# Attention and experts of a vision kernel: first layer norm ahead of the loop, experts gated ahead of their last layer and summed in a PSUM bank

## The chip, the cores and the metric

The kernel runs on one core of one Trainium2 chip. The metric is the device time of one execution in microseconds. Five engines take part: PE (TensorE, matmul), DVE (VectorE), ACT (ScalarE), POOL (GpSimd) and SP (SyncE, which here only issues DMAs). Each runs its own instruction list in order; they meet by semaphores. All data is f32.

## The reference, cut to what matters

For 128 images of 64 x 64 pixels: a Fourier neural operator with four layers makes a 64 x 64 token map `x` of each image (not touched here). Then, per image, with `T` = `D` = 64:

```
xn  = layernorm(x)                       # over the 64 channels
d   = shift(xn) - xn                     # one token back
r, k, v, w, a, g = projections of xn + d * x_mix[i]
o   = delta-rule recurrence over the tokens, normed, gated, @ W_o
h   = x + o
y   = layernorm(h)
gate = softmax(y @ gW + gb);  top 2 of 4, softmax over these, zero elsewhere
out = h + shared_mlp(y)
    + sum_e gate[e] * (relu(relu(y @ eW1[e] + eb1[e]) @ eW2[e] + eb2[e]) @ eW3[e] + eb3[e])
```

## The kernel before, in words

Four Fourier layers and a last image phase (`f`, lines 903 to 912 on PE, 1420 and 1429 on ACT, 1827 on DVE) fill some nine tenths of the time. In the last image phase SP loads one field of two images ahead of ACT's Gelu (L631) and, in four parts between these loads, the small weights of the attention and the experts (L653). Each of these weight loads raises `s_weights`, for which all engines wait before the attention. Then SP moves the tokens from `tok` to `stats_ax` (L640, semaphore `s_ax`); `ax` is a view of `stats_ax` with 64 x 64 columns, in which two images stand on the two halves of the partitions.

The attention loop has `TURNS` = 4 turns. A turn takes 2 x `GROUP` = 16 image pairs as two tiles `l` = 0, 1 of 128 partitions x 512 columns (`BANK`). Tile `l` owns the four PSUM banks `4 * l` to `4 * l + 3`, and slots in the SBUF area `arena` whose names are given out again and again (`SLOTS`). The order of the work is written out by hand: `PE_STEPS`, `ACT_STEPS` and `DVE_STEPS` list what each engine does in a turn, each step for tile 0 and then for tile 1. Every step raises its engine's step semaphore by one (`mark`), and `wait_ge(*step(name, turn, l))` waits until that step is done. At the head of a turn DVE waits until all three engines have done the turn before.

The steps that the change touches, with their lines:

- First layer norm. DVE copies the tile from `ax` (`x`, L1860). PE multiplies by `half_mean` (`mean1`, L925). DVE subtracts (`centred1`). ACT squares (L1448). PE: `var1`, L929. ACT: Ln (L1452), Exp with scale -0.5 (L1456), which gives the reciprocal root. DVE multiplies: `xn`. Then `delta0` (L1873, the first token of each image), `delta`, and six mixes (L1880 to L1895), each followed by a projection on PE (`pr` at L933, `pk` at L938, and so on; at L957 and L962 two matmuls run in the two halves of the rows). All `tensor_tensor` instructions of DVE have line 1841, that of the helper `tt`.
- Residual: `res` adds `x` and the output of `wo`.
- Second layer norm, then `logits` (L1173), the shared layers `s1` (L1177), `hs` (L1589), `s2a`, `s2b`, `ha` (L1593), `hb` (L1597), `s3` (L1190, L1191) into bank 3. DVE adds bias and residual in `res_s` (L2083), which frees bank 3.
- Gates: some 20 small DVE steps from `lg` to `tgate`, with ACT's `gexp` (L1601) and `topexp` (L1613) in between; PE turns the result (`gate_turn`, L1209), ACT copies it (`gate_rows`, L1621).
- Experts, e = 0 to 3: `e1a`, `e1b` (first layer for either image half, banks 0 and 1; L1195, L1199 for e = 0), `ea`, `eb` (ACT Relu, L1605 and L1609 for e = 0), `e2` (L1204/L1205, L1233/L1234, L1258/L1259, L1283/L1284; bank 3), `ec` (ACT Relu to `expert2`), `spread` (L1215, L1240, L1265, L1290: the gates of one expert spread over all rows, bank 2), `e3` (L1220, L1245, L1270, L1295; bank 0), `eo` (ACT, bias added, to `expert_out`; L1625, L1641, L1657, L1673), `w` (DVE, gate x `expert_out`) and `y` (DVE, added to `sum`).
- Out: PE turns `sum` (`out_turn`, L1300), ACT copies it (`out_rows`, L1677), SP stores it (L666).

Of the kernel before, what the change touches and what calls it, by code (L numbers as in the profile page):

```python
# [101 lines left out]
PE_STEPS = """mean1 var1 pr pk pv pw1 pa1 pg1a pg1b pw2 pvt pa2 pg2 w_turn kk_sum decay_sum p_nt p_n p_mt p_ab p_ak p_mv  # L102
q1_m x1_m t1_m q2_m x2_m t2_m q3_m x3_m t3_m q4_m x4_m t4_m q5_m t5_m u_m o_m mean2 bonus_m var2 wo mean3 var3
logits s1 s2a s2b s3 e1a0 e1b0 e2_0 gate_turn spread0 e3_0 e1a1 e1b1 e2_1 spread1 e3_1 e1a2 e1b2 e2_2 spread2 e3_2
e1a3 e1b3 e2_3 spread3 e3_3 out_turn""".split()
ACT_STEPS = """square1 ln1 rs1 r k0 v tw kk_sq ta ga gb sw vt sa g wT kk_ln kk_rs grow shrink grow_before neg_mv
Q1 Q2 Q3 Q4 Q5 U o square2 ln2 rs2 square3 ln3 rs3 hs ha hb gexp ea0 eb0 topexp
ec0 gate_rows eo0 ea1 eb1 ec1 eo1 ea2 eb2 ec2 eo2 ea3 eb3 ec3 eo3 out_rows""".split()
DVE_STEPS = """x centred1 xn delta0 delta m_r m_k m_v m_w m_a m_g ga_s gb_s log_decay a kkr ka kp kk_floor before_decay
kk b bd kd rd kkd NT n0 X0 xt0 XT0 MT AB AK  # L110
N1 X1 XT1 N2 X2 XT2 N3 X3 XT3 N4 X4 XT4 N5 XT5 rk centred2 on gn bonus o2 o3 res
centred3 y res_s lg gmax gsub gsum grec gate gt ge gd gm gc rank sel tmax tsub tsel tsum trec tgate
w0 y0 w1 y1 w2 y2 w3 y3""".split()
# [2159 lines left out]
```

## Time and profile before

| what | value |
| --- | --- |
| median of 3 runs (lowest, highest) | 7513.01 us (7508.83, 7516.77) |
| profiled execution, its own time | 7525.12 us |
| its span | 7523.2 us |
| PE busy | 5966.5 us, 79% |
| DVE busy | 5038.2 us, 67% |
| ACT busy | 4478.9 us, 60% |
| DMA queue q1, share of 16 engines | 74.9% |
| attention loop, from the first copy of `x` to the end | 6754.3 to 7523.2 us |

"Busy" is the time in which an engine runs instructions; an engine can be idle and still set the end by its answer's delay. The timeline merges neighbouring instructions of one line into a row, whose second number is the time from the first one's start to the last one's end and whose "x" is the count. A matmul of 128 x 512 f32 is two instructions, so that a step with two tiles has four. PEld is the loading of weights, beside the matmuls. The granted clock of PE is given as a share of its full speed.

### The profile page before, as it was taken

Reading aid. Unit: us, or ns where it says so; the run is one execution under the profiler, and the core shown is the slowest. Engines: PE = TensorE matmul, PEld = TensorE weight load, DVE = VectorE, ACT = ScalarE, POOL = GpSimd, SP = SyncE. Lnnn points to the kernel's source line nnn. Section 1 sums busy time; section 2 is a strip of 40 time slices with the busy share of each in tenths; the row PEclk is TensorE's granted clock in tenths of the full one; section 3 lists DMA queues with packets and bytes.
Section 4 is the critical chain, followed back from the end, with each engine's and each line's share of the span. In section 5 each row is a group of like instructions: output and inputs, shape, how many; then the busy total and the mean of one; then the engine's idle time right before and its main releaser. Section 6 shows DMA issues by size and latency. Waiting matters only on the chain.

```text
span 7523.2 us, 324467 instructions
## 1 busy us (share of the span) xinstructions
PE 5966.5 (79%) x141357; PEld 3713.8 (49%) x141357; DVE 5038.2 (67%) x7560; ACT 4478.9 (60%) x4373; POOL 523.1 (7%) x271
## 2 busy tenths in 40 slices
PE   5699978856888778757888788658888788877777
PEld 3577744345666533355666434456665222224444
DVE  3377789955888799846888799648888322224444
ACT  2266655534777655445777655437777899974444
POOL 3300000032000000040000000230000000000000
PEclk8899999988999999979999999879999999998888
DMA  7577789998999999898999999899999544430000
GB/s 195 178 273 275 275 307 315 312 301 313 386 385 380 351 317 313 287 337 335 382 383 388 328 313 314 288 318 378 380 382 379 189 158 157 157 113 5 4 4 4
DMA packets 483675, 2042.48 MB, mean 271 GB/s; under 512 B 64912, under 2 KB 262416, under 8 KB 380176
## 3 DMA queue, kind: packets, MB, share of 16 engines
q1 hardware_dynamic: 483472, 2039.61, 74.9%
q8 instruction: 147, 2.41, 0.1%
q14 instruction: 56, 0.46, 0.0%
HBM read 1261.45 MB, written 775.95 MB: 271 GB/s over the span
## 4 chain that ended last, share of the span: by engine, by line
PE 48%; DMA 22%; ACT 11%; issue 11%; DVE 6%; POOL 2%; ACTq 1%; SPq 1%; DVEq 0%; POOLq 0%
DMA arena<-field 14%; PE ps L732 10%; PE ps L716 8%; PE ps L832 7%; DMA tok<-spectra 7%; PE ps L825 6%; PE ps L903 3%; ACT arena L1399 3%; DVE arena L1707 3%; PE ps L849 3%; ACT arena L1420 3%; ACT arena L1429 2%; PE ps L814 2%; PE ps L912 2%; ACT arena L1312 2%
## 5 line engine op out<-in xcount | busy, mean ns | idle before, releaser
L1399 ACT ACTIVATE arena<-ps,small 128x1024 f32<-128x1024 f32 x1024 | 1081.8, 1107 | 573.3 <-PE ps L832 522.9
L1319 ACT ACTIVATE arena<-arena,norm 128x1024 f32<-128x1024 f32 x784 | 909.4, 1232 | 739.5 <-DMA arena<-field 715.2
L1772 DVE BATCH_NORM_STATS2 stats_ax<-arena 128x6 f32<-128x512 f32 x2048 | 1261.4, 677 | 128.4 <-ACT arena L1399 122.0
L1312 ACT ACTIVATE arena<-arena,norm 128x1024 f32<-128x1024 f32 x768 | 909.6, 1234 | 461.9 <-DMA arena<-field 461.7
L832 PEld LDWEIGHTS ps<-cst,arena 32*64 32x64 f32 x65536 | 796.6, 133 | 452.2 <-issue 400.5
L825 PE MATMUL ps<-arena,pw 64*64 64x512 f32 x6144 | 810.2, 633 | 246.8 <-ACT arena L1399 242.2
L1693 DVE STREAM_TRANSPOSE arena<-arena 128x1024 f32<-128x1024 f32 x784 | 905.9, 1224 | 38.4 <-ACT arena L1319 38.4
L832 PE MATMUL ps<-cst,arena 32*64 32x64 f32 x65536 | 845.1, 235 | 50.3 <-issue 50.3
L716 PE MATMUL ps<-arena,cst 64*32 64x512 f32 x6272 | 598.6, 593 | 312.2 <-DVE arena L1707 312.2
L732 PE MATMUL ps<-arena,cst 32*32 32x256 f32 x25088 | 760.1, 383 | 51.9 <-issue 28.5
L1782 DVE COPY arena<-ps 128x512 f32<-128x512 f32 x1024 | 634.1, 679 | 144.8 <-PE ps L861 144.6
L416 DVE COPY arena<-ps 128x512 f32<-128x512 f32 x768 | 477.4, 683 | 327.7 <-PE ps L849 327.5
L732 PEld LDWEIGHTS ps<-arena,cst 32*32 32x32 f32 x25088 | 471.0, 105 | 407.6 <-issue 287.0
L1429 ACT ACTIVATE arena<-ps,fc1b 128x1024 f32<-128x1024 f32 x512 | 542.0, 1114 | 88.2 <-PE ps L903 88.1
L1827 DVE STREAM_TRANSPOSE f_r<-ps 128x512 f32<-128x512 f32 x256 | 183.5, 717 | 593.9 <-PE ps L912 593.9
L849 PE MATMUL ps<-cst,arena 64*64 64x128 f32 x16384 | 518.3, 276 | 48.7 <-DMA arena<-products 47.7
L861 PE MATMUL ps<-cst,arena 128*128 128x128 f32 x4096 | 513.9, 279 | 9.1 <-DVE arena L416 4.1
L903 PE MATMUL ps<-arena,fc 64*128 64x512 f32 x2048 | 516.2, 623 | 5.9 <-issue 5.9
L1707 DVE STREAM_TRANSPOSE arena<-ps 128x1024 f32<-128x1024 f32 x392 | 467.0, 1230 | 70.9 <-PE ps L732 70.9
L716 PEld LDWEIGHTS ps<-arena,cst 64*32 64x32 f32 x6272 | 191.4, 105 | 636.4 <-issue 618.7
L849 PEld LDWEIGHTS ps<-cst,arena 64*64 64x64 f32 x16384 | 459.8, 135 | 70.0 <-issue 50.7
L825 PEld LDWEIGHTS ps<-arena,pw 64*64 64x64 f32 x6144 | 208.7, 136 | 544.9 <-issue 544.5
(347 smaller groups left out, 6188.9 us busy)
## 6 DMA issues: line engine op xcount, KB each, us to landing
arena<-field SPq DMA_DIRECT2D x448, 2048.0 KB, 9.4
field<-arena SPq DMA_DIRECT2D x256, 2048.0 KB, 12.4
products<-arena SPq DMA_DIRECT2D x128, 1024.0 KB, 8.9
arena<-products SPq DMA_DIRECT2D x256, 512.0 KB, 12.6
spectra<-arena SPq DMA_DIRECT2D x192, 512.0 KB, 4.0
tok<-spectra SPq DMA_DIRECT2D x96, 1024.0 KB, 12.2
arena<-in_wr SPq DMA_DIRECT2D x32, 512.0 KB, 10.6
arena<-in_wi SPq DMA_DIRECT2D x32, 512.0 KB, 12.3
```

What stands on the lines that cost most here:

```text
L716: mm = pe.matmul(ps[32 * j:32 * j + 32, 4 + b, :], cs["row_fwd"][HALF[b], o:o + 32], a_g[HALF[b], 1024 * ch + 512 * r:1024 * ch + 512 * r ...
L732: mm = pe.matmul(ps[32 * j:32 * j + 32, 2 * ch + q // 2, 256 * (q % 2):256 * (q % 2) + 256], cs["col_fwd"][32 * g:32 * g + 32, 32 * wh:32 ...
L825: pe.matmul(ps[HALF[b ^ (r % 2 * now)], 4 + r, :], pw[HALF[of], 0, 64 * of:64 * of + 64], c_y[buf][HALF[of], n * BANK:(n + 1) * BANK], sta ...
L832: mm = pe.matmul(ps[HALF[b ^ (r % 2 * now)], 4 + r, k * 64:k * 64 + 64], c_gt[buf][32 * r:32 * r + 32, o + 64 * b:o + 64 * b + 64], cs["co ...
L849: mm = pe.matmul(ps[HALF[b], 2 * g + j // 4, j % 4 * 128:j % 4 * 128 + 128], c_of[buf][HALF[g], o:o + 64], cs["row_inv"][HALF[g]], start=T ...
L903: pe.matmul(ps[:, 2 * (n % 3) + b, :], fc1[HALF[b], :], f_x[buf][HALF[b], px:px + BANK], start=True, stop=True).then_inc(f_hid[b].sem, 1)
L1312: act.activation(v, v, func, bias=norm[:, 1:2], scale=norm[:, 0:1]).then_inc(s_h.sem, 1)
L1319: act.activation(a_x[buf][:, cols], a_y[buf][:, cols], func, bias=norm[:, 1:2], scale=norm[:, 0:1]).then_inc(a_h.sem, 1)
L1399: act.activation(c_o[1 - buf][:, o:o + 2 * BANK], ps[:, bank:bank + 2, :].rearrange("p a b -> p (a b)"), ACT.Identity, bias=layer_bias).th ...
L1693: dve.transpose(dst, a_x[buf][:, 1024 * q:1024 * q + 1024]).then_inc(a_t1.sem, 1)
L1707: dve.transpose(dst, src).then_inc(a_t2.sem, 1)
L1772: dve.bn_stats(stats[:, 8 - 8 * buf + n, :], c_o[1 - buf][:, n * BANK:(n + 1) * BANK]).then_inc(c_bn.sem, 1)
```

## The change

What it does:

1. The first layer norm of all `GROUPS` = 8 tiles is computed between the landing of the tokens and the loop, step by step over all eight (eight banks of PSUM, one a tile), with semaphores of its own. Its result stays in `xn_all`, which is the memory of `tok`. The loop reads `xn_all` and `ax` at an address that depends on the turn; the steps `x`, `mean1`, `centred1`, `square1`, `var1`, `ln1`, `rs1` and `xn` go from the lists.
2. `lg` waits for `logits`; `res_s` stands at the end of the turn.
3. `ec` (in `expert2`) is multiplied by the spread gate into `weighted` or `expert_out` in turn, and `e3` multiplies that and accumulates in bank 3 on top of `s3`. The bias of the last layer comes in by `bias3`, four matmuls a tile of the gates' rows with `gb3`, a 32 x 4 x 128 table of `eb3`. The steps `eo` and `y` go. `e2` writes bank 0, not 3.
4. The orders `eb`, `ea` and `gate_rows`, `ec0` are swapped, and `e3` of an expert comes after `e1` of the next.
5. A memset of `gb3` on POOL and eight small loads into it on SP, ahead of the first field load of the last image phase.

The diff, cut to its core (PE and ACT for one expert, the others alike):

```diff
+        gb3 = sb("gb3", [32, 4, 128])
+        xn_all = tok.rearrange("p w q t -> p (w q t)")
+        n_centred, n_square = area(0, GROUPS * BANK, GROUPS * BANK)
+        group = lambda ap, i: ap[:, i * BANK:(i + 1) * BANK]
 # SP, after the Fourier layers
+            gate_bias = [(gb3[8 * c + 4 * b:8 * c + 4 * b + 4, c, 64 * b:64 * b + 64], bias3) for c in range(4) for b in range(2)]
+            for dst, src in gate_bias:
+                sp.dma_start(dst, src, allow_slow_non_contiguous=True).then_inc(s_weights.sem, 16)
 # PE, ahead of the loop
+            for i in range(GROUPS):
+                pe.matmul(ps[:, i, :], cs["half_mean"], group(ax, i), start=True, stop=True).then_inc(p_mean.sem, 1)
+            for i in range(GROUPS):
+                pe.wait_ge(*p_square.at(i))
+                pe.matmul(ps[:, i, :], cs["half_mean"], group(n_square, i), start=True, stop=True).then_inc(p_var.sem, 1)
 # ACT, ahead of the loop
+            for i in range(GROUPS):
+                act.wait_ge(*p_centred.at(i))
+                act.activation(group(n_square, i), group(n_centred, i), ACT.Square).then_inc(p_square.sem, 1)
+            for i in range(GROUPS):
+                act.wait_ge(*p_var.at(i))
+                act.activation(group(n_square, i), ps[:, i, :], ACT.Ln, bias=eps[:, 0:1]).then_inc(p_log.sem, 1)
+            for i in range(GROUPS):
+                act.wait_ge(*p_log.at(i))
+                act.activation(group(n_square, i), group(n_square, i), ACT.Exp, scale=-0.5).then_inc(p_root.sem, 1)
 # DVE, ahead of the loop
+            for i in range(GROUPS):
+                dve.wait_ge(*p_mean.at(i))
+                dve.tensor_tensor(group(n_centred, i), group(ax, i), ps[:, i, :], ALU.subtract).then_inc(p_centred.sem, 1)
+            for i in range(GROUPS):
+                dve.wait_ge(*p_root.at(i))
+                dve.tensor_tensor(group(xn_all, i), group(n_centred, i), group(n_square, i), ALU.mult).then_inc(p_xn.sem, 1)
+            dve.wait_ge(*p_xn.at(GROUPS - 1))
 # PE, the gates' bias and expert 1 (after spread0); each line below for l in range(2)
+                    for c in range(4):
+                        mm = pe.matmul(ps[:, 4 * l + 3, 128 * c:128 * c + 128], gb3[:, c, :], t["gate_rows"][0:32, 0:128], start=False, stop=False)
-                    pe.wait_ge(*step("ec0", turn, l))
-                    pe.matmul(ps[:, 4 * l + 0, :], bd['eW3_0'], t["expert2"], start=True, stop=True).then_inc(*mark("e3_0", l))
-                    pe.wait_ge(*step("eo0", turn, l))
-                    pe.matmul(ps[:, 4 * l + 0, :], up['eW1_1'][hp], t["y"][hp], start=True, stop=True).then_inc(*mark("e1a1", l))
                     pe.matmul(ps[:, 4 * l + 1, :], up['eW1_1'][hp], t["y"][hp], start=True, stop=True).then_inc(*mark("e1b1", l))
+                    pe.wait_ge(*step("ec0", turn, l))
+                    pe.matmul(ps[:, 4 * l + 0, :], up['eW1_1'][hp], t["y"][hp], start=True, stop=True).then_inc(*mark("e1a1", l))
+                    pe.wait_ge(*step("w0", turn, l))
+                    pe.matmul(ps[:, 4 * l + 3, :], bd['eW3_0'], t["weighted"], start=False, stop=False).then_inc(*mark("e3_0", l))
-                    pe.wait_ge(*step("eb1", turn, l))
+                    pe.wait_ge(*step("ea1", turn, l))
+                    (e2_1 into bank 4 * l + 0, then spread1 behind w0 as before)
 # ACT, expert 1
-                    act.activation(t["expert_out"], ps[:, 4 * l + 0, :], ACT.Identity, bias=vec['eb3_0']).then_inc(*mark("eo0", l))
+                    act.wait_ge(*step("w0", turn, l))
                     act.wait_ge(*step("e2_1", turn, l))
-                    act.activation(t["expert2"], ps[:, 4 * l + 3, :], ACT.Relu, bias=vec['eb2_1']).then_inc(*mark("ec1", l))
+                    act.activation(t["expert2"], ps[:, 4 * l + 0, :], ACT.Relu, bias=vec['eb2_1']).then_inc(*mark("ec1", l))
 # DVE, gates and experts
+                    dve.wait_ge(*step("logits", turn, l))
                     (lg)
-                    tt(t["weighted"], t["expert_out"], P(l, 2), ALU.mult).then_inc(*mark("w0", l))
-                    tt(t["sum"], t["sum"], t["weighted"], ALU.add).then_inc(*mark("y0", l))
+                    tt(t["weighted"], t["expert2"], P(l, 2), ALU.mult).then_inc(*mark("w0", l))
+                    (w1, w3 into expert_out, w2 into weighted; w2 waits for e3_0, w3 for e3_1)
+                    dve.wait_ge(*step("e3_3", turn, l))
+                    dve.scalar_tensor_tensor(out=t["sum"], in0=P(l, 3), scalar=vec['sb3'], in1=t["h"], op0=ALU.add, op1=ALU.add).then_inc(*mark("res_s", l))
```

## Rows read from the trace of the kernel before

**Rows 1.** Stretches: one turn. Busy us per engine (instructions), PE clock, DMA share, GB/s.

```profile
7137.40:7328.90 191.50, 141.70 (x1830) 89.78 (x1830) 87.01 (x172) 80.06 (x126) 0.00 (x0) 0.87 0.02 5
```

**Rows 2.** Timeline, last turn's head: start, us, what [idle before, releaser].

```profile
7328.93 0.76 DVE L1860 TENSOR_SCALAR arena<-stats_ax 128x512 f32 x2 [2.21 <-ACT arena L1677]
...
7341.32 0.29 DVE L1873 TENSOR_SCALAR arena<-arena 128x8 f32<-128x8 f32 x2
...
7343.51 3.78 PE L933 MATMUL ps<-arena,bdw 128*128 128x512 f32 x4 [6.77 <-DVE arena L1880]
...
7347.08 2.13 PE L938 MATMUL ps<-arena,bdw 128*128 128x512 f32 x4
```

**Rows 3.** Timeline, head of turn 0, from the tokens' landing.

```profile
6753.79 0.15 DVE L1836 TENSOR_SCALAR halved<-vecs 128x1 f32<-128x1 f32 x1 [10.40 <-DMA stats_ax<-tok]
...
6762.67 1.28 ACT L1456 ACT_TABLE_LOAD   x1
...
6763.97 1.15 ACT L1456 ACTIVATE arena<-arena 128x512 f32<-128x512 f32 x2
...
6765.84 0.29 DVE L1873 TENSOR_SCALAR arena<-arena 128x8 f32<-128x8 f32 x2
...
6771.60 3.15 PE L938 MATMUL ps<-arena,bdw 128*128 128x512 f32 x4
```

**Rows 4.** Timeline, gates and first expert of turn 2.

```profile
7280.75 1.26 ACT L1597 ACTIVATE arena<-ps,vecs 128x512 f32<-128x512 f32 x2
...
7282.61 1.61 DVE L2083 SCALAR_TENSOR_TENSOR arena<-ps,vecs,arena 128x512 f32<-128x512 f32 x2 [12.15 <-PE ps L1191]
...
7283.35 0.69 PE L1195 MATMUL ps<-arena,upw 64*128 64x512 f32 x1
...
7284.80 0.35 ACT L1601 ACTIVATE gates<-gates 128x32 f32<-128x32 f32 x2 [2.79 <-DVE gates L1841]
...
7288.80 0.35 ACT L1613 ACTIVATE gates<-gates 128x32 f32<-128x32 f32 x2 [1.35 <-DVE gates L1841]
...
7290.33 0.41 PE L1209 MATMUL ps<-cst,gates 128*32 128x128 f32 x2 [1.39 <-DVE gates L1841]
...
7290.97 2.05 PE L1215 MATMUL ps<-arena,cst 32*128 32x128 f32 x16 [0.23 <-ACT arena L1621]
```

**Rows 5.** Timeline, later experts of turn 2, four 64-row matmuls of turn 3.

```profile
7308.98 0.64 PE L1258 MATMUL ps<-arena,dnw 128*64 128x512 f32 x1 [0.50 <-ACT arena L1649]
...
7310.85 2.05 PE L1265 MATMUL ps<-arena,cst 32*128 32x128 f32 x16
...
7312.82 1.98 PE L1270 MATMUL ps<-arena,bdw 128*128 128x512 f32 x4
...
7325.44 1.28 DVE L1841 TENSOR_TENSOR arena<-arena 128x512 f32<-128x512 f32 x2
...
7354.29 0.69 PE L957 MATMUL ps<-arena,upw 64*128 64x512 f32 x1
...
7356.21 1.98 PE L966 MATMUL ps<-arena,bdw 128*128 128x512 f32 x4
```

**Rows 6.** Stretches: ahead of `e3_0`, `e3_0` itself, one later expert. Columns as in rows 1.

```profile
7285.30:7292.90 7.60, 4.32 (x28) 2.54 (x26) 4.63 (x31) 4.08 (x10) 0.00 (x0) 1.00 0.00 1
...
7292.90:7296.50 3.60, 3.60 (x6) 1.18 (x4) 0.63 (x1) 0.69 (x1) 0.00 (x0) 0.53 0.00 0
...
7308.98:7318.07 9.09, 8.59 (x36) 3.98 (x36) 2.58 (x4) 5.27 (x9) 0.00 (x0) 1.00 0.01 2
```

**Rows 7.** SP's waits at the last image phase's start: us in total, times, longest.

```profile
SPq L630 <- ACT arena L1420: 15.9, 2, 12.2
```

**Rows 8.** Timeline of the same stretch.

```profile
5874.70 13.17 SPq L631 DMA_DIRECT2D arena<-field  x2
...
5894.76 2.08 ACT L1420 ACTIVATE arena<-arena,norm 128x2048 f32<-128x2048 f32 x1
```

**Rows 9.** Source `L640`, small issues: duration in ns, min/median/max.

```profile
L640 SPq DMA_DIRECT2D stats_ax<-tok x16: 619/878/3825, 6565.2 to 6749.4; - x16
```

More of the change, by code:

```diff
@@ L98, in constants @@
     return out
-PE_STEPS = """mean1 var1 pr pk pv pw1 pa1 pg1a pg1b pw2 pvt pa2 pg2 w_turn kk_sum decay_sum p_nt p_n p_mt p_ab p_ak p_mv
+PE_STEPS = """pr pk pv pw1 pa1 pg1a pg1b pw2 pvt pa2 pg2 w_turn kk_sum decay_sum p_nt p_n p_mt p_ab p_ak p_mv
 q1_m x1_m t1_m q2_m x2_m t2_m q3_m x3_m t3_m q4_m x4_m t4_m q5_m t5_m u_m o_m mean2 bonus_m var2 wo mean3 var3
[L104 to L109, printed above, removed]
+logits s1 s2a s2b s3 e1b0 e1a0 e2_0 gate_turn spread0 bias3 e1b1 e1a1 e3_0 e2_1 spread1 e1b2 e1a2 e3_1 e2_2 spread2 e1b3 e1a3 e3_2 e2_3 spread3 e3_3 out_turn""".split()
+ACT_STEPS = """r k0 v tw kk_sq ta ga gb sw vt sa g wT kk_ln kk_rs grow shrink grow_before neg_mv
+Q1 Q2 Q3 Q4 Q5 U o square2 ln2 rs2 square3 ln3 rs3 hs ha hb gexp eb0 ea0 topexp gate_rows ec0 eb1 ea1 ec1 eb2 ea2 ec2 eb3 ea3 ec3 out_rows""".split()
+DVE_STEPS = """delta0 delta m_r m_k m_v m_w m_a m_g ga_s gb_s log_decay a kkr ka kp kk_floor before_decay
 kk b bd kd rd kkd NT n0 X0 xt0 XT0 MT AB AK
 N1 X1 XT1 N2 X2 XT2 N3 X3 XT3 N4 X4 XT4 N5 XT5 rk centred2 on gn bonus o2 o3 res
-centred3 y res_s lg gmax gsub gsum grec gate gt ge gd gm gc rank sel tmax tsub tsel tsum trec tgate
-w0 y0 w1 y1 w2 y2 w3 y3""".split()
+centred3 y lg gmax gsub gsum grec gate gt ge gd gm gc rank sel tmax tsub tsel tsum trec tgate
+w0 w1 w2 w3 res_s""".split()
 SLOTS = [
@@ L1615, in _ @@
                     t = tiles[l]
-                    act.wait_ge(*step("e2_0", turn, l))
-                    act.activation(t["expert2"], ps[:, 4 * l + 3, :], ACT.Relu, bias=vec['eb2_0']).then_inc(*mark("ec0", l))
-                for l in range(2):
-                    t = tiles[l]
                     act.wait_ge(*step("gate_turn", turn, l))
@@ L1623, in _ @@
                     t = tiles[l]
-                    act.wait_ge(*step("e3_0", turn, l))
-                    act.activation(t["expert_out"], ps[:, 4 * l + 0, :], ACT.Identity, bias=vec['eb3_0']).then_inc(*mark("eo0", l))
+                    act.wait_ge(*step("e2_0", turn, l))
+                    act.activation(t["expert2"], ps[:, 4 * l + 0, :], ACT.Relu, bias=vec['eb2_0']).then_inc(*mark("ec0", l))
+                for l in range(2):
+                    t = tiles[l]
+                    act.wait_ge(*step("e1b1", turn, l))
+                    act.activation(t["expert1_1"], ps[:, 4 * l + 1, :], ACT.Relu, bias=vec['eb1_1']).then_inc(*mark("eb1", l))
                 for l in range(2):
@@ L2079, in _ @@
                     tt(t["y"], t["h_centred"], t["h_rstd"], ALU.mult).then_inc(*mark("y", l))
-                for l in range(2):
-                    t = tiles[l]
-                    dve.wait_ge(*step("s3", turn, l))
-                    dve.scalar_tensor_tensor(out=t["sum"], in0=P(l, 3), scalar=vec['sb3'], in1=t["h"], op0=ALU.add, op1=ALU.add).then_inc(*mark("res_s", l))
                 G = lambda l, i: gates[:, l, i, :].rearrange('p (c e) -> p c e', e=E)
@@ L2198, in _ @@
-                for l in range(2):
-                    t = tiles[l]
-                    dve.wait_ge(*step("w3", turn, l))
-                    tt(t["sum"], t["sum"], t["weighted"], ALU.add).then_inc(*mark("y3", l))
+                    dve.wait_ge(*step("e3_3", turn, l))
+                    dve.scalar_tensor_tensor(out=t["sum"], in0=P(l, 3), scalar=vec['sb3'], in1=t["h"], op0=ALU.add, op1=ALU.add).then_inc(*mark("res_s", l))
     return nc
```

248 lines of the change are left out of this document (106 added, 142 removed).

## The prediction

> **What bounds the kernel now.** Read the page's slices first: the change lies wholly in the attention and expert loop behind the last image phase, the final tenth of the span. Three views are then needed. The stretches show one turn of that loop at 191.5 us with PE busy for 141.7, DVE 87.0 and ACT 80.1 [rows 1]: nobody is full, so each turn is a relay between the three engines, and what counts is the chain of waits in program order. The timeline of a turn's start shows the first link: from DVE's copy of `x` at 7328.93 to the first `delta` at 7341.32 are 12.39 us of short work handed from engine to engine [rows 2]. The timeline of a turn's end shows the other two links: the gates (DVE) stand idle for 12.15 us behind a residual sum that waits for PE [rows 4], and each expert takes 9.09 us with PE busy for 8.59 [rows 5, 6]. Nothing before the loop changes but one memset and eight small loads.
>
> **Part 1, the first layer norm.** In turns 1 to 3 it goes from the path entirely. DVE's first instruction after the turn's release becomes `delta0`; I leave 0.4 us for the waits and register work that now stand ahead of it, so 12.4 - 0.4 = 12.0 us go, three times: -36.0. The step's own waits vanish (`x`, `mean1`, `square1`, `var1`, `ln1`, `rs1`, `xn`). What is late next is `m_r` and PE's `pr` behind it, as now. The reads of `xn` and `x` at an address taken from a register are hidden: each costs a register step ahead of it, and the copy of `x` in rows 2 already has such addresses, its two tiles taking 0.76 us together.
>
> The prologue does all eight groups once, before turn 0. It begins when the tokens land, 6753.79 [rows 3]. PE: eight means are 16 instructions. From rest it issued four at `L933` and most of the next four at the low clock (3.78 us for four, starts 0.85 us apart); in turn 0 `L938` still needs 3.15 us [rows 3], so some seven starts are slow: 7 x 0.85 + 9 x 0.43 = 9.8 us. The fast 0.43 is `L1270`, four in 1.98 us [rows 5]. Eight variances are 16 x 0.43 = 6.9: PE ends at 16.9 us with its last result's latency. DVE (1.28 for two tiles [rows 5]) and ACT (1.26 [rows 4]) keep pace with the means. ACT changes its table to Ln, runs beside the variances and ends one tile behind, at 18.0. The table for Exp is 1.28 us, and eight Exp at 1.15 for two are 4.6 [rows 3]: 23.9. The last `xn` is 0.65, the wait and the loop's entry 0.5: `delta0` of turn 0 starts at 25.0 us, where it stood at 6765.84 - 6753.79 = 12.05 [rows 3]. That is +13.0.
>
> One item lies between: in turns 1 to 3 `L938` is fast after one slow start (2.13 us), in turn 0 after three (3.15) [rows 2, 3]; the removed layer norm had kept PE a little active. I charge half of that 1.0 us in each of three turns: +1.5. Bounds: -1.0 and +3.1. If all 16 mean instructions are slow the prologue costs 3.8 more. An ACT table load of 1.28 us, so far hidden at the turn's head, could come before `tw` instead: between 0 and 4 x 1.28 = 5.1; I take 0, since Exp ran before Tanh before the change too. Sum of part 1: -36.0 + 13.0 + 1.5 = -21.5 us.
>
> **Part 2, the gates start earlier.** Now `lg` stands behind `res_s`, which waits for `s3`; DVE starts it at about 7284. After the change `lg` to `gsub` run in DVE's idle time once the logits are there, and `gexp` starts when ACT has finished `hb`, 7280.75 + 1.26 = 7282.0 instead of 7284.80 [rows 4]. But `topexp` is queued on ACT behind the four Relus `eb0` and `ea0`, and these wait for PE: the expert's first layer follows `s3` at 7283.35 [rows 4], its first result is there some 1.1 us later (two starts and the last one's latency), the four Relus at about 0.65 follow PE's pace at first and the fourth ends near 7287.25. From `topexp` to `gate_turn` are 7290.33 - 7288.80 = 1.53 us [rows 4], so `gate_turn` comes at 7288.8: -1.55 us, not the 2.8 that `gexp` gains. `gate_rows` ahead of `ec0` costs nothing, since `ec0` is not wanted before `e1a1`.
>
> **Part 3, the experts.** Before, PE's last layer `e3` went through an ACT copy with bias (`eo`) into `expert_out`, and bank 0 was shared by `e3` and the next `e1a`: a serial chain e3, eo, e1, Relu, e2. After it, `eo` goes (two ACT tiles an expert), the four additions into `sum` go (two DVE tiles an expert), and `e3` of expert k-1 stands on PE between `e1` and `e2` of expert k, filling the time of the Relus. Per expert on PE: `e1` 1.92 (four 64-row matmuls, as `L957`/`L962` to `L966`), `e3` 4 x 0.43 = 1.72, `e2` 7310.85 - 7308.98 = 1.87, `spread` 7312.82 - 7310.85 = 1.97 [rows 5]: 7.48. Do the others keep up? ACT has six tiles of 0.64, 3.9 us, and the first Relu of `ea` ends 3.3 us after `e1` starts, before `e3` lets `e2` go at 3.6. `ec` is done at 6.3, `e1a` wants it at 7.5. `w` of the second tile ends 0.9 into the next expert, `e3` wants it at 1.9 or later. So PE sets the pace.
>
> From the start of `spread0` to the release of the next turn it was 7328.93 - 7290.97 = 37.96 us. After: `spread0` 1.97, the new `bias3` (16 instructions of the same shape) 1.97, three experts 22.4, then the tail: `w3` of the second tile 0.8, its `e3_3` 1.0, `res_s` 0.8, and from there to release as now, 7328.93 - (7325.44 + 1.28) = 2.2 [rows 2, 5]: 4.8 to 4.9. Together 31.3, so -6.7. With the gates -8.2 a turn, in the last turn too: 4 x 8.2 = -33 us.
>
> Here the clock must be weighed. Before the change PE runs `e3_0` at a granted clock of 0.53 for 3.6 us, after a stretch of 7.6 us in which it was busy for 4.32; with 8.59 of 9.09 us busy the clock is 1.00 [rows 6]. After the change the same stretch has some 1.9 us of idle time in 8.1. I take full clock there; if it stays low, `e1` and `e3_0` cost 1.8 us more a turn, 7.2 in all. The Trainium skill, page "TensorE: Matmul & The Clock Gate" (Part 1: The HAM clock gate), says that the default state is the slow one and activity releases it; rows 6 agree. By that rule the fuller stretch speaks for the full clock, and the sum would be -54.5 rather than -47.
>
> **Part 4, before the loop.** A memset of `gb3` on POOL at the program's start: SP's first wait behind it is some 20 us later, 0. Eight loads of `eb3`, read with a stride. They go ahead of the first field load, at 5874.70 [rows 8], for which SP waited 15.9 - 12.2 = 3.7 us [rows 7]: so much is free, and eight issues at some 0.7 us, between the least and the median of the small ones [rows 9], take 5.6. The load, late by 2, feeds the ACT instruction at 5894.76 [rows 8]; 20.1 us lie between, and a field's load takes some 8 to 9, so 11 or 12 are to spare. Bounds: 0, and with the longest of these, 3.8 us, 8 x 3.8 - 3.7 - 12 = +15. I take 0. The Trainium skill, page "DMA: Bandwidth & Descriptors" (the table of pitfalls), says that a strided last dimension lowers to one descriptor per element: 8 x 4 x 64 = 2048 here. No row of before has such a load; the rule is what speaks for the upper bound.
>
> **Sum.** -21.5 - 33 = -54.5 us. The profiled execution took 7525.1 us for a span of 7523.2, and lies 12.1 above the median of 7513.0; I apply the difference to both: 7470.6 profiled, **7458.5** timed.
>
> **Rivals.**
> A, low clock behind the gates: -47, 7466. For it: it is so now, and the gates still leave gaps. Against: those gaps shrink, and `bias3` fills another 2 us.
> B, a new wait in place of the old: the relay in the expert loop (`w` to `ec`, `ec` to `e1a`, `e3` to `w`) keeps 9.09 instead of 7.48, 3 x 1.6 x 4 = 19 us less: -35, 7478. For it: three new cross-waits an expert. Against: each has 1 us or more to spare by the numbers above.
> C, the eight element loads hold up the last image phase by their upper bound: -40, 7473.
> D, slower than before: the expert stretch, now nearly without PE idle time, is granted the low clock throughout. `e1`, `e3` and `e2` (5.5 us an expert) double: 3 x 5.5 x 4 = +66, so +12, 7525. It decides once more than 54.5/66 = 83% of that stretch is slow. Against: 8.59 of 9.09 us busy had 1.00 [rows 6].
> E, part 1 returns what it takes, for instance by a prologue in which the engines don't overlap and slower heads of turns: -33 or a little more of part 2 alone stays, 7480.
>
> **Chances.** The forecast 0.60 (its own range 7449 to 7468), A 0.13, B 0.10, C 0.04, E 0.06, D 0.03, and 0.04 that gain and loss meet within the measurement's bound. A change under 0.2% (15 us) can't be told from none. Faster 0.93, same 0.04, slower 0.03. The range takes in A, C and B and the bounds of the clock: 7445 to 7482.
>
> **What would show it.** Turns 1 to 3 last 172 us (191.5 - 12.0 - 8.2, plus 0.5) between releases, turn 0's first `delta` starts 25 us after the tokens land. `spread` to `spread` is 7.5 us; DVE's 12 us idle time ahead of `res_s` is gone from there and `lg` follows the logits. ACT has 32 tiles `eo` fewer, DVE 32 additions and 8 copies fewer. The forecast fails if the expert period stays over 8.5 us, if PE's clock behind `spread0` is near 0.5, if the first `delta` of turn 0 is later than 30 us, or if the last image phase begins later or has a gap at its third image.

## The result, and the profile after

The kernel with the change takes 7472.6 us (median of 4 runs, 7469.3 to 7477.3), the kernel before beside it 7514.9 (4 runs, 7508.8 to 7520.8): a ratio of 0.9944, 95% interval 0.9927 to 0.9961, or -42 us (-29 to -55). A second measurement gave 7466.0 against 7509.8, ratio 0.9940 (0.9923 to 0.9957). The forecast was 7458.5 with a range of 7445 to 7482: faster, as said, by some 12 us less. The first measurement lies outside the forecast's own range without its rivals (7449 to 7468), the second inside it.

The profiled execution took 7469.3 us. This is its page, down to the DMA packets:

```profile
span 7467.2 us, 324386 instructions
...
PE 5945.7 (80%) x141421; PEld 3712.0 (50%) x141421; DVE 5018.5 (67%) x7520; ACT 4443.3 (60%) x4331; POOL 523.8 (7%) x272
...
DMA packets 485755, 2042.48 MB, mean 274 GB/s; under 512 B 66992, under 2 KB 264496, under 8 KB 382256
```

The span fell by 56.0 us, from 7523.2. Not all of it is the change's. The tokens land (DVE's first instruction behind their load starts) at 6744.9 here and at 6753.8 before [rows 3]. In the second measurement of the changed kernel they land at 6739.6, and the kernels below, which up to that point are the kernel before or after, show 6733.8 to 6760.9. So the 8.9 us are the spread of the phases ahead of the loop. From here on everything is read between the tokens' landing and the end: 769.4 us before, 722.4 after (724.9 in the second measurement), **-47.1** (-44.6).

The stretches of the kernel after: the prologue, then the four turns, cut near the first `delta0` of each (columns as in [rows 1]):

```profile
6744.86:6768.70 23.84, 15.66 (x32) 6.63 (x32) 10.63 (x18) 16.71 (x26) 0.00 (x0) 0.86 0.00 0
6768.70:6942.80 174.10, 134.46 (x1838) 88.92 (x1838) 79.31 (x160) 66.78 (x108) 0.00 (x0) 0.88 0.01 3
...
7116.60:7290.90 174.30, 134.02 (x1838) 88.35 (x1838) 79.28 (x160) 66.69 (x108) 0.00 (x0) 0.87 0.02 5
```

A turn went from 191.5 us [rows 1] to 174.2, where 172 was forecast. PE still is busy for only 134 of them: the turn is a relay as before. ACT's 126 instructions are 108, DVE's 172 are 158 to 160.

The timeline of the prologue answers to [rows 3]. Its columns are start, length, engine, line, operation, count, and the idle time before with its releaser:

```profile
6744.88 8.80 PE L938 MATMUL ps<-stats_ax,cst 128*128 128x512 f32 x16 [11.49 <-DMA stats_ax<-tok]
...
6753.52 7.03 PE L941 MATMUL ps<-arena,cst 128*128 128x512 f32 x16
...
6756.38 4.89 ACT L1465 ACTIVATE arena<-ps,eps 128x512 f32<-128x512 f32 x8
...
6762.59 4.27 ACT L1468 ACTIVATE arena<-arena 128x512 f32<-128x512 f32 x8
...
6768.72 0.33 DVE L1869 TENSOR_SCALAR arena<-tok 128x8 f32 x2 [0.57 <-DVE tok L1844]
```

The engines overlap as worked out, and `delta0` of turn 0 (L1869) starts 23.9 us after the landing (25.0 forecast). PE's 16 mean instructions take 8.8, not 9.8; in the second measurement of this kernel they take 10.0, and `delta0` starts at 25.1.

The timeline of a later turn's head answers to [rows 2]:

```profile
7114.75 0.60 ACT L1678 ACTIVATE arena<-ps 128x512 f32<-128x512 f32 x1 [0.30 <-PE ps L1317]
7116.57 0.33 DVE L1869 TENSOR_SCALAR arena<-tok 128x8 f32 x2 [2.57 <-issue]
7116.86 0.68 DVE L1849 TENSOR_TENSOR arena<-tok 128x504 f32 x1
7118.75 0.68 DVE L1849 TENSOR_TENSOR arena<-tok 128x504 f32 x1 [1.21 <-issue]
...
7120.15 3.75 PE L947 MATMUL ps<-arena,bdw 128*128 128x512 f32 x4 [5.44 <-DVE arena L1878]
```

The layer norm is gone from it. But the last `out_rows` (L1678) ends at 7115.35 and DVE starts 1.22 us later, and between the two tiles of `delta` (L1849) another 1.21 us pass. Behind both stands "issue": the profile shows nothing that DVE waited for. The forecast had 1.0 us for the first (0.6 as in the kernel before, and 0.4 for register work) and nothing for the second.

The timeline of the gates and expert 1 in turn 2 answers to [rows 4] and [rows 5]:

```profile
7239.48 0.19 DVE L1849 TENSOR_TENSOR gates<-ps,gbs 128x32 f32<-128x32 f32 x1 [1.37 <-PE ps L1186]
...
7254.58 0.35 ACT L1627 ACTIVATE gates<-gates 128x32 f32<-128x32 f32 x2
...
7256.04 0.39 PE L1221 MATMUL ps<-cst,gates 128*32 128x128 f32 x2
...
7256.68 2.05 PE L1227 MATMUL ps<-arena,cst 32*128 32x128 f32 x16 [0.25 <-ACT arena L1631]
...
7258.57 2.06 PE L1232 MATMUL ps<-arena,gb 32*128 32x128 f32 x16
...
7260.56 1.22 PE L1237 MATMUL ps<-arena,upw 64*128 64x512 f32 x1
...
7267.79 2.05 PE L1257 MATMUL ps<-arena,cst 32*128 32x128 f32 x16
...
7275.47 2.05 PE L1282 MATMUL ps<-arena,cst 32*128 32x128 f32 x16
```

`lg` (L1849 at 7239.48) now follows the logits. `topexp` (L1627) starts with no idle time of ACT ahead of it: it queues behind the Relus, as forecast. `spread` to `spread` (L1257 to L1282) is 7.68 us, 9.09 before. What is new is the first layer of expert 1 (L1237): it lasts from 7260.56 to 7264.01, against 1.92 for the same layer of expert 2. The granted clock of the three stretches `spread0` with `bias3`, this layer, and a whole later expert (columns as in [rows 6]):

```profile
7256.68:7260.50 3.82, 3.82 (x32) 3.65 (x32) 1.38 (x2) 1.26 (x3) 0.00 (x0) 0.97 0.00 0
7260.56:7264.00 3.44, 3.44 (x9) 1.20 (x8) 0.00 (x0) 0.69 (x1) 0.00 (x0) 0.55 0.00 0
...
7267.79:7275.47 7.68, 7.68 (x38) 3.73 (x36) 1.38 (x2) 3.91 (x6) 0.00 (x0) 1.00 0.01 2
```

PE was busy without a break for 3.8 us, all of it 32-row matmuls, and then ran at 1.2 GHz for 3.4 us. Before, `e3_0` stood right behind `spread0`, and the low stretch lay in it [rows 6].

### The profile page after: what moved, and what is told of

Same layout as the page of the kernel before. It is cut to its first block, busy times and chain, and to the rows that moved or that the text cites. A ratio compares the mean times of both kernels' runs of the same rounds, so it can differ in the third digit from the quotient of the medians.

```text
span 7467.2 us, 324386 instructions
## 1 busy us (share of the span) xinstructions
PE 5945.7 (80%) x141421; PEld 3712.0 (50%) x141421; DVE 5018.5 (67%) x7520; ACT 4443.3 (60%) x4331; POOL 523.8 (7%) x272
## 2 busy tenths in 40 slices
DMA packets 485755, 2042.48 MB, mean 274 GB/s; under 512 B 66992, under 2 KB 264496, under 8 KB 382256
## 4 chain that ended last, share of the span: by engine, by line
PE 49%; DMA 21%; ACT 11%; issue 10%; DVE 6%; POOL 2%; ACTq 1%; SPq 1%; DVEq 0%; POOLq 0%
DMA arena<-field 14%; PE ps L749 10%; PE ps L733 8%; PE ps L849 7%; DMA tok<-spectra 7%; PE ps L842 6%; PE ps L920 3%; ACT arena L1416 3%; DVE arena L1708 3%; PE ps L866 3%; ACT arena L1437 3%; ACT arena L1446 2%; PE ps L831 2%; PE ps L929 2%; ACT arena L1329 2%
```

## The experiments

Times below are of the stretch between landing and end, unless called timed. A turn is read from the first mix (`m_r`) to that of the next turn. "Gates" is `logits` to `spread0`, "experts" is `spread0` to the end of `out_rows`. Where the table gives one value, the turns agree within 0.3 us; the last three rows have exceptions.

| kernel | stretch | turns 0 to 2 | gates | experts |
| --- | --- | --- | --- | --- |
| before | 769.4 | 193.2, 191.2, 191.1 | 21.1 | 37.3 |
| after | 722.4 | 174.9, 174.2, 174.0 | 19.0 | 32.65 |
| part 1 alone | 751.0 | 181.6, 180.9, 181.0 | 20.8 | 37.1 |
| parts 2 and 3 alone | 743.0 | 184.7, 187.2, 184.4 | 19.2 | 32.66 |
| turns written out | 710.6 | 170.7, 170.6, 170.7 | 19.2 | 32.63 |
| fixed addresses | 724.5 | 174.8, 174.1, 174.0 | 19.3 | 32.66 |
| no `bias3` | 708.6 | 171.4, 170.6, 170.7 | 19.0 | 29.23 |
| `bias3` later | 720.3 | 173.3, 174.0, 174.0 | 19.1 | 31.20 |
| `e3` in its old place | 746.0 | 180.4, 178.0, 180.7 | 19.2 | 36.99 |
| gates early, nothing else | 763.0 | 190.2, 189.3, 189.7 | 20.0 | 36.1, once 37.1 |
| fillers, turns written out | 681.8 | 169.0, 161.3, 164.0 | 14.8, 16.4 | 32.6, in turn 0 34.2 |
| the same, `bias3` later | 674.3 | 162.5, 160.5, 161.1 | 14.8, 16.4 | 31.17, in the last turn 32.8 |

**The parts apart.** Two kernels, each with one half of the change.

```diff
 # part 1 alone: the kernel before, with
+            (prologue over 8 tiles; xn and x read from xn_all and ax)
 # parts 2 and 3 alone: the kernel after, with the old head of the turn
+mean1 var1 square1 ln1 rs1 x centred1 xn   (in the step lists)
```

> Only the first layer norm ahead of the loop; gates and experts as before. My theory (the parts add up, and each is as large as the landmarks of the two traces say): prologue 11.8 us longer up to turn 0's first delta, heads of turns 1 to 3 shorter by some 10.4 us each instead of the 12.0 forecast, because DVE gets its first two tiles late; the attention stretch is shorter by 19 us (750 instead of 769.4), timed -15 to -24. Rival (the parts help each other, above all by PE's clock): clearly less than 17 us here, and the sum of this kernel and the next falls short of 47.

> Only gates early, experts gated ahead of the last layer and summed in a bank; first layer norm in the loop as before. Theory: the other 28 us of the 47, 6.9 a turn, timed -23 to -33. Rival (parts help each other): under 24.

Measured: part 1 alone -18.4 us, timed 7507.4 against 7526.0 (ratio 0.9971, 0.9960 to 0.9981). Parts 2 and 3 alone -26.4, timed 7500.3 (0.9962, 0.9948 to 0.9976). The sum of both is -44.8, of the whole change -47.1: the parts add up, and neither takes back what the other gives. With part 1 alone the heads of turns 1 to 3 (`out_rows` to `m_r`) gain 10.5 to 10.9 us each; the 12.0 of the forecast isn't reached, so most of the shortfall at the head is part 1's own. But the heads of parts 2 and 3 alone, whose instructions are those of before, are 0.4 to 0.7 us longer than before: some of it comes with the other half.

**The gaps at the head: jump or register addresses.** DVE's list is reached by a jump back and its operands' addresses depend on the turn. One kernel writes the four turns out, which takes away both. The other keeps the loop and gives the two tiles constant addresses (its turns all read turn 0's tokens).

```diff
 # turns written out, all four engines
-            with dve.Fori(0, TURNS) as turn:
+            for turn in range(TURNS):
 # fixed addresses (xn the same way in six more places)
-                    tt(t["h"], ax[:, bass.ds((2 * turn + l) * BANK, BANK)], P(l, 1), ALU.add)
+                    tt(t["h"], ax[:, l * BANK:(l + 1) * BANK], P(l, 1), ALU.add)
```

> The changed kernel with the four turns of the attention written out, no loop and no register addresses. Theory L (late instructions after the loop's jump: DVE 0.75 us before the first delta0 and 1.1 us between the two tiles' delta, three times): both gaps go, turns 1 to 3 are 1.5 to 2 us shorter, attention stretch 722.3 minus 5 to 6. Rival R (register address computation): the same here, told apart by the next kernel. Rival N (the gaps are a wait that the profile doesn't name, e.g. on semaphores): they stay, and the stretch is 722.

> The changed kernel, with the loop, but every turn reads xn and x of turn 0's two tiles, at constant addresses (so turns 1 to 3 compute the wrong images: that part is left out). Theory L: the gaps at the head of turns 1 to 3 stay (0.7 to 1.0 us before delta0, 1.0 to 1.2 us between the tiles' delta), the turn stays within 0.5 us of 174.1. Rival R: both gaps go and the turn is 172.2 to 172.6 us.

The timeline of DVE at the same head, turns written out:

```profile
7115.88 0.25 DVE L1870 TENSOR_SCALAR arena<-tok 128x8 f32<-128x8 f32 x2 [1.44 <-ACT arena L1679]
7116.04 1.27 DVE L1850 TENSOR_TENSOR arena<-tok 128x504 f32<-128x504 f32 x2
```

and with the loop and fixed addresses:

```profile
7133.51 0.25 DVE L1869 TENSOR_SCALAR arena<-tok 128x8 f32<-128x8 f32 x2 [2.45 <-issue]
7133.67 1.27 DVE L1849 TENSOR_TENSOR arena<-tok 128x504 f32<-128x504 f32 x2
```

Written out, DVE starts 0.09 us after `out_rows` and is named as released by it, and the two tiles of `delta` follow each other: the first mix comes 1.35 us after `delta0`, not 2.6 to 2.8. With fixed addresses the second gap goes too (1.34), while the first stays at 1.10 to 1.24. Turn 0 of the kernel after has register addresses and no jump before it, and no second gap either (1.48). So the first gap needs the jump and not the register addresses, and the second needs the jump and the register steps together: neither side of the expectation holds by itself.

How long the first gap is depends on more than the jump. Counted at the heads of turns 1 to 3, in us:

| kernel | DVE's last instruction of a turn to its first of the next | first gap, from the end of `out_rows` |
| --- | --- | --- |
| before | 2.1 to 2.2 | 0.60 to 0.66 |
| gates early, nothing else | 2.2 to 2.3 | 0.26 to 0.82 |
| part 1 alone | 2.2 to 2.4 | 0.86 to 1.05 |
| parts 2 and 3 alone | 2.6 to 2.9 | 1.23 to 1.54 |
| after | 2.6 to 2.8 | 1.20 to 1.40 |
| fixed addresses | 2.5 to 2.6 | 1.10 to 1.24 |
| turns written out | 1.44 | 0.09 |

With a loop DVE is idle for 2.1 to 2.9 us from its own last instruction on, and `out_turn` and `out_rows`, which lie in the same time, hide a part. In gates early DVE ended 2.0 us ahead of `out_rows` in two of the turns, and the gap was only 0.26 and 0.31 there. The kernel with parts 2 and 3 alone has the copy of `x` at its head, with the register addresses of before, and still the long gap: its extra 0.6 to 0.9 us come with the end of the turn, not with the addresses at the head. What at the end of the turn does it isn't shown.

What follows the jump can be seen in the DMA queues. The view of the kernel after in 7112 to 7121 us, with packets, megabytes and share:

```profile
q1 hardware_dynamic: 2112, 0.52, 28.5%
q8 instruction: 2, 0.03, 1.8%
q14 instruction: 3, 0.02, 0.8%
```

and of the written-out kernel in 7111 to 7120:

```profile
DMA packets 2112, 0.52 MB, mean 58 GB/s; under 512 B 2112, under 2 KB 2112, under 8 KB 2112
...
q1 hardware_dynamic: 2112, 0.52, 28.2%
```

The five packets of instructions are there only with the loop (the kernel before has four at its head in 7324 to 7334); whose they are isn't shown. The Trainium skill, page "Advanced Engine Details and Errata" (Control Flow Timing), gives 108 ns for a compare-and-branch. The first gap of 1.1 to 1.4 us is ten times that, so the branch by itself isn't the price. That DVE waits for these packets fits, but it was only argued.

The turns written out gain 11.7 us in all, twice the 5 to 6 expected, timed 7463.1 against 7526.0 (ratio 0.9914, 0.9898 to 0.9931). The heads of three turns give 2.3 to 2.6 each, 7.5 together; 5.1 more are in `m_r` to `logits` (117.5 a turn against 118.8), spread over many steps and not traced to a cause, and 0.9 net is lost in the rest, mostly the prologue and the gates. Fixed addresses gain nothing as a whole (724.5; timed 7486.3, one run): the 1.2 to 1.5 us won at the head of a turn are lost behind it. This is PE at the head of turn 3 with fixed addresses:

```profile
7309.67 3.78 PE L947 MATMUL ps<-arena,bdw 128*128 128x512 f32 x4 [3.92 <-DVE arena L1878]
7313.24 2.71 PE L951 MATMUL ps<-arena,bdw 128*128 128x512 f32 x4
```

and in the kernel after:

```profile
7294.13 3.78 PE L947 MATMUL ps<-arena,bdw 128*128 128x512 f32 x4 [5.43 <-DVE arena L1878]
7297.70 1.94 PE L951 MATMUL ps<-arena,bdw 128*128 128x512 f32 x4
```

`pk` (L951) has 2.7 us instead of 1.9: a start that comes earlier stays slow for longer, and the clock rises at nearly the same place, 8.5 us behind the end of `out_rows` in both. What is won ahead of such a rise can be lost again. It isn't always: with the turns written out, the head is shorter still and the clock rises 5.2 us behind `out_rows`, so that `pk` has 1.9.

**The bias by matmul.** No run of before could show what `bias3` does besides its own length. One kernel leaves it out (the last layer's bias is then missing from the output), another puts it behind expert 1's first layer.

```diff
-bias3 e1b1 e1a1 e3_0
+e1b1 e1a1 e3_0            (no bias3)
+e1b1 e1a1 bias3 e3_0      (bias3 later)
```

> The changed kernel without the step bias3 (the experts' last bias eb3 is left out of the result). Theory: nothing hides it, 16 instructions of 1.97 us stand on the path: turn 172.2 instead of 174.2, attention stretch -8. Rival H (e1a1 would wait for ec0 in its place): -3 or less. Rival K (PE's clock is better without the 32-row matmuls, so that e1 of expert 1 is fast): turn 170.7.

> The changed kernel with bias3 between e1 of expert 1 and e3_0, no longer directly behind spread0. Theory K (two stretches of 32-row matmuls in a row, behind the gaps of the gates, are what takes PE's clock down for e1 of expert 1; bias3 itself costs its 1.97 us): e1 of expert 1 runs at the high clock, 1.92 instead of 3.44 us, spread0 to the end of out_rows 31.1 instead of 32.65, turn 172.5. Rival M (the low clock follows the gates' gaps by a delay and then meets whatever stands there): the low clock falls on bias3 or e3_0, spread0 to out_rows 31.1 to 32.7, and e3_0 is slow (over 3 us) where e1 was.

PE without `bias3`, turn 2:

```profile
7244.87 2.05 PE L1220 MATMUL ps<-arena,cst 32*128 32x128 f32 x16 [0.25 <-ACT arena L1619]
7246.85 0.69 PE L1225 MATMUL ps<-arena,upw 64*128 64x512 f32 x1
...
7248.77 1.98 PE L1234 MATMUL ps<-arena,bdw 128*128 128x512 f32 x4
```

and the granted clock in the same layer with `bias3` behind it:

```profile
7247.12:7249.05 1.93, 1.93 (x10) 0.71 (x9) 0.69 (x1) 0.69 (x1) 0.00 (x0) 1.00 0.00 0
```

Without it (timed 7450.6, one run, before 7509.8), the layer starts at once behind `spread0` and takes 1.92 us. The experts shrink by 3.42 us, not by the 1.97 that `bias3` occupies: the other 1.5 are the low clock, as the expectation's rival K had it. The turn is 3.3 to 3.6 shorter. Put later, `bias3` costs its own length only (experts -1.45), yet turns 1 and 2 stay at 174.0 (172.5 expected), because `m_r` to `logits` is 1.0 to 1.6 us longer in turns 1 to 3 of this run, 0.7 to 0.8 of it in `pk`, which again has 2.7 us; timed 7456.2 (one run, before 7508.0). `e3_0` is fast too (1.98), so the low stretch was not merely moved to the next step. The local effect is settled, the gain of the turn isn't. What it is about the 32-row matmuls (their rows, their 128 columns or their number) was not taken apart: no run puts another work of the same length behind `spread0`.

**The order of `e3`.** The forecast had two reasons for the shorter expert: `eo` is gone, and `e3` fills the time of the Relus. This kernel is the one after, with `e3` of an expert ahead of the next expert's first layer.

```diff
-spread0 bias3 e1b1 e1a1 e3_0 e2_1 spread1 e1b2 e1a2 e3_1
+spread0 bias3 e3_0 e1b1 e1a1 e2_1 spread1 e3_1 e1b2 e1a2
```

> The changed kernel with e3 of an expert directly behind its spread, ahead of the next expert's e1, as in the kernel before. Theory: PE then waits for the Relus after e1 again; period of an expert 8.9 to 9.0 instead of 7.69 us, turn +3.8. So of the 4.7 us that three experts gained most is the order of e3, and 1 us is the absence of eo. Rival (eo's absence was the gain, the order is worth nothing since PE is full): period 7.7, turn 174.

PE around `e2_2` in turn 2:

```profile
7290.70 2.05 PE L1250 MATMUL ps<-arena,cst 32*128 32x128 f32 x16
7292.67 1.98 PE L1255 MATMUL ps<-arena,bdw 128*128 128x512 f32 x4
7294.59 0.69 PE L1259 MATMUL ps<-arena,upw 64*128 64x512 f32 x1
...
7297.92 0.64 PE L1268 MATMUL ps<-arena,dnw 128*64 128x512 f32 x1 [1.34 <-ACT arena L1649]
```

PE waits 1.34 us for ACT's Relu ahead of `e2_2`, and the next `spread` starts at 7299.79: a period of 9.09, exactly the old one. So in a later expert the order is the whole gain. Dropping ACT's copy `eo` gives nothing with the old order, where the expectation had given it a part; the new order with `eo` kept was not run. The experts lose 4.3, the turn 3.8 to 6.7, of which the part above 4.3 lies in slow stretches elsewhere; timed 7501.7 (one run, before 7509.8). Here `e3_0` stands behind `bias3`, and it is the slow one (3.4 to 3.7 us), while `e1` of expert 1 has 1.98.

**The gates early, on the kernel before.** Only `lg` and `res_s` move.

```diff
-res_s lg gmax gsub gsum        (DVE's steps; res_s waits for s3)
+lg gmax gsub res_s gsum        (lg waits for logits)
```

> The kernel before with one edit: lg, gmax and gsub stand ahead of res_s on DVE and wait for the logits. Theory: the chain of the gates gains the 1.5 to 2.1 us that it gained in the changed kernel (logits to spread0 19.0 instead of 21.1), turn 189.0 to 189.8 instead of 191.1. Rival (res_s then comes late and keeps e2_0 from bank 3): e2_0 later, the gain is under 0.5.

Measured: 763.0, -6.4 in four turns; one timed run, 7509.9 against 7508.0, is within what can't be told from none. Gates 20.0, -1.05 instead of the -2.05 that the whole change gives. The timeline of turn 2 shows where the other microsecond is:

```profile
7269.05 0.35 ACT L1592 ACTIVATE gates<-gates 128x32 f32<-128x32 f32 x2
...
7269.77 1.61 DVE L2092 SCALAR_TENSOR_TENSOR arena<-ps,vecs,arena 128x512 f32<-128x512 f32 x2 [8.41 <-PE ps L1182]
...
7271.29 0.27 DVE L2096 TENSOR_REDUCE gates<-gates 128x8 f32<-128x32 f32 x2
...
7275.03 0.35 ACT L1604 ACTIVATE gates<-gates 128x32 f32<-128x32 f32 x2 [0.66 <-DVE gates L1832]
```

`gexp` (L1592) starts at 7269.05, but `gsum` (L2096) only at 7271.29, right behind `res_s` (L2092), which still stands in the chain; in the kernel after it follows `gexp` by 0.27 us. So `topexp` (L1604) waits 0.66 us for DVE, where in the kernel after it queues behind the Relus. The trace speaks for `res_s` at the end of the turn as the rest of the gain; no run moves it there alone. The swap of `gate_rows` and `ec0` gives nothing here, since `gate_rows` waits for PE and not for `ec0`. `e3_0` ran at the high clock in three of four turns (1.98 us for its four instructions, where [rows 6] show 3.60), which fits the shorter idle time of PE ahead of `spread0`; no run here takes that apart from chance.

**The clock itself.** With the turns written out a turn has 170.7 us, both gaps are gone, and PE's granted clock is 0.88. These two kernels add matmuls whose result nobody reads (fillers), 26 and 27 a turn, wherever PE waits longest: at the head, ahead of `p_nt`, `wo` and the gates' `logits`. The diff has the counts of the second, which also puts `bias3` behind expert 1's first layer.

```diff
+            def fill(bank, count):
+                for _ in range(count):
+                    pe.matmul(ps[:, bank, :], cs["half_mean"], ax[:, 0:BANK], start=True, stop=True)
+                fill(3, 12)      # ahead of the wait for kkd
+                fill(0, 8)       # ahead of the wait for o3
+                fill(3, 4)       # ahead of the wait for y
+                fill(3, 3)       # behind out_turn
```

> The changed kernel with its turns written out, and PE given extra matmuls of 128x512 whose results nobody reads, in its longest idle times of a turn: 11 ahead of p_nt, 7 ahead of wo, 4 ahead of logits, 4 after out_turn. Theory C (PE's low clock after each idle time costs time on the path): pr/pk, p_nt, wo/mean3, s1/s2 and e1 of expert 1 run at the high clock, 7 to 9 us a turn less than the written-out kernel's 170.7, turn 162 to 164, attention stretch 675 to 685 instead of 710.6. Rival D (the low clock lies where other engines set the pace, or does not stay high for fillers): turn 169 to 171. Rival E (the fillers stand in the way of the next real step): turn over 171.

> The written-out kernel with fillers, with bias3 behind e1 of expert 1 as in the first kernel of this call, and 3 fillers at the head, 12 ahead of p_nt, 8 ahead of wo, 4 ahead of logits. Theory: turn 160 to 162 (161.3 to 164.0 with the fillers alone), attention stretch 670 to 679, time against before 0.986 to 0.989. Rival M: no gain over the kernel with fillers, stretch 680 to 684.

One turn of the second, as a stretch, and the fillers ahead of `p_nt`:

```profile
7089.00:7249.30 160.30, 146.28 (x1892) 92.03 (x1891) 78.14 (x158) 66.64 (x108) 0.00 (x0) 0.99 0.02 4
```

```profile
7112.68 10.46 PE L940 MATMUL ps<-stats_ax,cst 128*128 128x512 f32 x24
7124.55 2.08 PE L1017 MATMUL ps<-arena 64*64 64x64 f32 x64 [1.41 <-DVE arena L1851]
```

against the kernel after at the same place:

```profile
7156.57 3.68 PE L1018 MATMUL ps<-arena 64*64 64x64 f32 x64 [11.65 <-DVE arena L1849]
```

The clock is 0.99 over a turn in which PE has 54 instructions more (1892, not 1838) and is busy for 146.3 us instead of 133.5, and which lasts 160.5 instead of 170.6. `p_nt` takes 2.1 us instead of 3.7, `wo` 2.0 instead of 3.8, and `pr` 2.0 in turns 1 to 3 instead of the 3.4 of the written-out kernel. Timed 7423.4 against 7509.8 (0.9889, 0.9872 to 0.9905) for the first, and 7420.5 against 7508.0 (0.9888, 0.9872 to 0.9905) for the second: **87 us under the kernel before, twice what the change alone gives.** Part of it is the writing out, which alone had the ratio 0.9914. A turn written out without fillers is 10.1 us longer than the second's; 1.5 of them are `bias3`'s place. The two can't be told apart by time, though the stretch of the second is 7.5 us shorter. In the first, expert 1's first layer was still slow (3.4 to 3.8 us): the fillers don't reach that place, `bias3` behind it does, in three of four turns. In the last turn that layer was slow (3.3 us) though only `spread0` stood ahead of it. And turn 0 of the first has 169.0 us where 162 to 164 were expected, with four low stretches in it, that of its head among them: the fillers don't hold the clock everywhere.

**The kernel after, again**, for the spread of the stretches.

> The changed kernel once more, on the same chip as the kernel with fillers. Both theories: attention stretch 722 to 723 us again, since it repeats within 1 us; time against before between 0.9930 and 0.9960. It is the comparison for the others of this call.

Measured: stretch 724.9, not the 722 to 723 expected, turns 176.5, 173.7 and 174.4, gates 19.05, experts 32.66, landing to `delta0` 25.1. Steps of fixed length agree to 0.02 us, what depends on the clock by 1 or 2 us a turn.

## Why the prediction was right, and where it was off

The forecast's steps against the two profiled stretches, in us; the first three are part 1:

| step | forecast | measured |
| --- | --- | --- |
| prologue, landing to `delta0` | +13.0 | 23.86 - 12.05 = +11.8 |
| heads of turns 1 to 3, `out_rows` to `m_r` | -36.0 | 11.8 - 43.5 = -31.7 |
| slower `pr` and `pk` | +1.5 | -0.1 (`m_r` to `logits` and turn 0's head) |
| gates, four turns | -6.2 | 76.0 - 84.3 = -8.3 |
| experts, four turns | -26.8 | 130.6 - 149.2 = -18.6 |
| loads ahead of the loop | 0 | 0 |
| sum | -54.5 | -46.9 of -47.1 |

**Part 1.** The mechanism was right: the stall at the head goes entirely, and the prologue costs a third of it once. The prologue was 1.2 us too dear in this run, where the clock rose after some four starts rather than seven. In the ten profiled kernels that have it, it takes 23.6 to 25.1 us, by where the clock rises; the 25.0 is inside. The heads were mis-sized. The forecast left 0.4 us for "the waits and register work that now stand ahead" and called the register addresses hidden, by the copy of `x` in [rows 2]. The shortfall is 1.4 us a turn. Some 1.2 of it is the gap between the two tiles of `delta`, which goes with fixed addresses: this is the register work that was called hidden. The copy of `x` was no proper witness, since it had no gap between its tiles behind the same jump. The rest is the start, 1.2 to 1.4 us behind `out_rows` where 1.0 was charged. The register addresses aren't the reason for that one, since with fixed addresses it is 1.1 to 1.2; it comes with the jump, and with what parts 2 and 3 put at the end of the turn. Why `delta` with register addresses is late behind a jump, and the copy of `x` isn't, stays open.

**Part 2.** Right in its mechanism, with `topexp` behind the Relus as the limit, and 0.5 us a turn better than said. By the trace of the kernel with the gates early, half of its gain comes from `res_s` leaving the chain.

**Part 3** is the step that failed most in size: -4.65 us a turn instead of -6.7. Of the 2.0 missing, 1.5 are the low clock in expert 1's first layer. 0.4 are the period, 7.68 instead of 7.48 in two of them: from `e3` to the next `e2` PE needs 1.92, not the 4 x 0.43 = 1.72 that was charged. The rest is 0.1. The argument "PE sets the pace" was right, and rows show it: PE has no idle time in a later expert.

**The rivals.** A, the low clock behind the gates, was the one that came nearest: it is there, at 1.5 us a turn instead of 1.8, in `e1` and not in `e3_0`. One of the forecast's own signs of failing, a clock near 0.5 behind `spread0`, came true (0.55 in `e1`). That A's 7466 is what the second measurement gave is in part luck: the clock there makes up some 6 us, the heads and the period another 6, and terms that were too pessimistic took the sum back to 7.6. The forecast had argued that `bias3` fills another 2 us and so speaks for the high clock. It does the opposite: without it the clock stays. The forecast had taken support from the Trainium skill, page "TensorE: Matmul & The Clock Gate" (Part 1: The HAM clock gate), by which activity releases the clock. The turns with fillers agree (up to 0.99 against 0.88); the place behind `bias3`, where PE was busy for all of the 3.82 us before the fall, doesn't agree with the reading that the forecast gave it. B failed: the period left 9.09 and took the forecast's value within 0.2. C failed. The eight loads, issued in 4.15 us, and the field load behind them:

```profile
5861.58 4.15 SPq L665 DMA_DIRECT2D gb<-in_vecs  x8
5866.19 12.76 SPq L641 DMA_DIRECT2D arena<-field  x2
```

The issues were forecast at 5.6, and the Gelu that [rows 8] show 20.1 us behind the field load's issue starts 19.6 us behind it, at 5885.83. From the first Gelu of the phase it is 24.39 us after and 24.36 before: nothing waited. The packets under 512 bytes rose by 66992 - 64912 = 2080 (64912 being the count of before), of 485755 - 483675 in all. By the rule of the Trainium skill, page "DMA: Bandwidth & Descriptors" (the table of pitfalls), it would be 2048 more: the trace agrees within 32. They cost the path nothing. D failed: later experts have 1.00. E failed: part 1 alone gives -18.4.

So two terms were too large, by 4.3 and 8.2 us, and three were too pessimistic, by 1.2, 1.6 and 2.1: 7.6 us net. Without this cancelling the stretch would have missed by 12.5. The median's difference of -42 is smaller still than -47; its interval holds the -47.

## What to carry to other kernels

When PE runs a relay, price each removed wait together with the clock at the place behind it. A microsecond won just ahead of a rise of the clock can be lost to a rise that comes no earlier, while work whose result nobody reads (here 26 matmuls of 128 x 512 a turn) was worth 7 us a turn on average. Try a long run of 32-row matmuls behind larger ones rather than ahead of them: here the place alone was worth 1.5 us a turn locally. A loop's jump has a price at each turn's head, which shows as "issue" in front of the first instruction with all releasers long done. Count it from the engine's own last instruction, since other work can hide it: with few turns, write them out.

## What the runs showed of the hardware that was not expected

- Some 4 us of 32-row matmuls back to back (`spread0` and `bias3`) were followed by at least 3.4 us at 1.2 GHz, in every turn of the seven profiled kernels that had the two in this place. With 2.0 us of them followed by 64-row ones, in three kernels, the clock stayed in 11 of 12 turns.
- Some 26 matmuls a turn whose result nobody reads shortened the stretch from 710.6 to 681.8 us, and to 674.3 with `bias3` later (27 of them).
- Around the jump back of a loop DVE is idle for 2.1 to 2.9 us from its last instruction to its next, of which 0.3 to 1.5 lay behind the step that it had to wait for; written out, that is 0.09. Where its first instructions are the two of `delta` with addresses from a register, the second tile is 1.2 us late again.
